# Attention and expert layer on eight cores: scores in fp32 on 32-row groups of the array, in place of bfloat16 parts gathered through memory

## The chip, the cores and the metric

The kernel runs on all eight cores of one Trainium2 chip; one program, each core with its own share of the queries. The time is the device time in microseconds of the slowest core. TensorE's granted clock is given as a share of full speed (2.4 GHz; the lower level is 1.2 GHz, a share of 0.5). PE is TensorE, DVE VectorE, ACT ScalarE, POOL GpSimd, SP SyncE, which here issues all DMAs.

## What is computed

X is 2048 rows of 256. Two steps, each with a layer norm ahead and the input added behind:

```python
# attention: 16 heads of 16
Q = (X @ Wq.T + bq).reshape(B, S, H, d_head) * scale      # K alike; V without scale
scores = jnp.where(causal, einsum('bqhd,bkhd->bhqk', Q, K), -inf)
out = einsum('bhqk,bkhd->bqhd', softmax(scores), V) @ Wo.T + bo
# experts: 8 of 256 x 256, the two highest of 8 logits, softmax of those two as gates
out = sum over e of gate[..., e] * (x @ We[e] + be[e])
```

## The kernel before

Core c owns the queries c, c + 8, c + 16 and so on: 256 of them (`NQ`), in two blocks (`QB`) of 128. Every core computes keys and values for all 2048 rows, in four chunks of 512 (`NC`, `CW`); a key tile is 128 keys. Since queries of a core are eight apart, block 0 needs the first 8 key tiles and block 1 all 16, and the causal edge runs through the last 8 tiles of each.

*The order.* `schedule()` writes one list, `ORDER`, by hand; each engine walks it and takes the items that are its own: `moments`/`norm` (layer norm, DVE with a power on POOL), `T`/`TQ` (transposes of x), `K`, `Q`, `V` (projections, fp32, 128x128 weights), `M` (maxima), `turn` (maxima to where scores can use them), `S` and `PV` (a unit's scores and values), `D`, `B` (sums and their reciprocals), `W3`, `W` (output projection), `T2`, `L`, `gexp`, `gate`, `GT`, `GB`, `E` (the experts). PE's results go to PSUM: projections ahead of the first unit through a ring of four banks (the two `ST` buffers), `M` and the small items of the stream through three banks (`M_RING`), scores through the two `ST` buffers of two banks each, values through one bank `OB`, late experts through a ring of five.

*Scores by parts.* Keys and queries are split into three bf16 parts each (high, middle, low). `split_high` (ACT, L683) takes the high part, `split_rest` (DVE, L830) the remainder, `split_middle` (ACT, L691) and `low` (POOL, L967) the other two. SP stores them to memory (L418) and `gather_queries` (L397) and `gather_keys` (L406) bring them back so that the 16 features of a head lie six times beneath each other in `Qo` and `Ko`: three copies of the high part, two of the middle, one of the low one (`RUNS`). One matmul over 96 + 3 rows then gives the six products that matter, with three rows of `Ko` at one (L388) against three rows of `Qo` that hold the negative maximum in three bf16 parts.

*Maxima.* A softmax needs each query's maximum before the exp. `M` items compute scores with 32 queries of four heads as weights (four column groups of the array, L509) against 256 or 512 keys; DVE reduces the bank (L869; L874 with the causal mask added, and a read of its accumulator). `fold` takes the last maximum, POOL's `split_maxima` splits it, `turn` transposes it on PE (L520), and ACT's `place_maxima` (L699) writes it into `Qo`.

*Units.* A unit (`UNITS`) is one query block, four heads and two key tiles: eight bf16 matmuls of up to 128 columns (L605), then exp on ACT (L732, or L729 twice for an edge unit), for edge units a mask on POOL (L985, L986), then eight fp32 matmuls of values on four column groups (L626), three units later (`PV_LAG`). There are 48 units, 16 full ones and 32 edge units, whose widths fall from 128 to 16 queries. `first_query` gives the columns left out. Counted over all units the scores stream 34,816 columns of one head and 128 keys.

The experts' weights are loaded into the memory of `xT` once all its readers are done (L442). `WARM_UP` matmuls on zeroes (L635) run while x is loaded.

Of the kernel before, what the change touches and what calls it, by code (L numbers as in the profile page):

```python
# [12 lines left out]
P = 128  # L30
# [8 lines left out]
BIG = 3e38  # L39
# [8 lines left out]
QB = NQ // P  # L48
HG = 4
NG = H // HG  # L50
HF = H // FC
BQ = P // HG
SB = P // BQ
KB = BQ * CORES
EDGE = P // CORES
VW = 32
NP = NG // 2
PARTS = 3


RUNS = [(0, 3, 0), (1, 2, 3), (2, 1, 5)]
TERMS = sum(copies for _, copies, _ in RUNS)
SR = TERMS * DH
SX = SR + PARTS
# [3 lines left out]
PV_LAG = 3  # L68
P_SLOTS = 4
K_SLOTS = 4  # L70
R_SLOTS = 3
# [5 lines left out]
LAST_UNIT = {(qb, g): max(n for n, u in enumerate(UNITS) if u[:2] == (qb, g)) for qb in range(QB) for g in range(NG)}  # L77

# [23 lines left out]
EDGE_UNITS = [n for n in range(NU) if has_edge(n)]  # L102


def maxima(qb, g, blocks=range(SB)):

    return [("M", g, b, c) for b in (SB * qb + x for x in blocks) for c in range(KB * (b + 1) // CW + (b + 1) * KB % CW // KB)]
# [10 lines left out]
def cuts(c):  # L118
    return [("cut", c, f) for f in range(FC)]


def middles(c):
    return [("mid", c, f) for f in range(FC)]


# [4 lines left out]
def spread(at, items, first, last):  # L130

    for n, item in enumerate(items):
        at[first + n * (last - first + 1) // len(items)].append(item)


def schedule():

    order = [("moments", CHUNK_JOBS[0]), ("moments", OWN_JOB), ("norm", CHUNK_JOBS[0]), ("norm", OWN_JOB)]  # L150
    order += transposes(0) + [("TQ",), ("moments", CHUNK_JOBS[1]), ("norm", CHUNK_JOBS[1])] + keys(0) + cuts(0)
    order += [("Q", 0), ("cut", 0)] + transposes(1) + middles(0) + [("Q", 1), ("cut", 1), ("mid", 0), ("mid", 1)]
    order += [("moments", CHUNK_JOBS[2])] + keys(1) + cuts(1) + middles(1) + [("norm", CHUNK_JOBS[2])] + values_of(0)[:1]
    near = [m for g in range(NG) for m in maxima(0, g, range(0, 2))]
    far = [m for g in range(NG) for m in maxima(0, g, range(2, SB))]
    order += [("moments", CHUNK_JOBS[3])] + values_of(0)[1:] + [("norm", CHUNK_JOBS[3])] + values_of(1)[:1] + transposes(2)
    order += values_of(1)[1:] + keys(2)[:1] + near[:3] + keys(2)[1:] + near[3:6] + cuts(2) + values_of(2)[:1] + near[6:]
    order += transposes(3) + middles(2) + far[:1] + keys(3)[:1] + far[1:4] + keys(3)[1:] + far[4:6] + cuts(3) + values_of(2)[1:]
    order += far[6:8] + [("turn", 0, 0)] + far[8:9] + middles(3) + values_of(3)[:1] + far[9:12] + [("turn", 0, 1)]

    at = [[] for _ in range(NU)]
    at[0] += values_of(3)[1:] + far[12:14]
    at[1] += far[14:]
    for g in range(2, NG):
        at[3 * g - 3].append(("turn", 0, g))
    early = [[m for m in maxima(1, g) if m[3] < NC - 1] for g in range(NG)]
    late = [[m for m in maxima(1, g) if m[3] == NC - 1] for g in range(NG)]
    for g, (start, end) in enumerate([(2, 8), (9, 18), (19, 27), (28, 35)]):
        spread(at, early[g] + late[g], start, end)
        at[end + 3].append(("turn", 1, g))  # L170
# [46 lines left out]
def build_program(nc, X, Xq, WqT, WkT, WvT, WoT, bq, bk, bv, bo, Wr, We, be, ident, sumsel, trimask, edgemask, out):  # L217
    ctx = ExitStack()
    with ctx:
# [141 lines left out]
        def _(sp):  # L361
# [21 lines left out]
            for c in range(2, NC):  # L383
                load_x(c)
# [685 lines left out]
```

## Time and profile before

| | |
|---|---|
| median of 3 runs | 178.06 us (175.99 to 179.1) |
| profiled execution, slowest core | span 177.8 us (all cores: 170.2 to 177.8) |
| around the span | 178.06 - 177.8, some 0.3 us |
| TensorE matmul busy | 135.3 us, 76% |
| VectorE, ScalarE, GpSimd busy | 100.5, 70.3, 61.5 us |
| granted clock of TensorE, mean | 0.903 |

A span runs from the first to the last instruction of a core. Busy is the union of an engine's instructions; a matmul's record lasts until its results are out, while the next may already stream.

### The profile page before, as it was taken

How to read it: one execution, taken by the hardware profiler on the slowest of the kernel's cores; microseconds unless marked ns; L12 is line 12 of the kernel's file. 1: busy time of each engine (PE TensorE's matmuls, PEld its weight loads, DVE VectorE, ACT ScalarE, POOL GpSimd, SP SyncE). 2: the span in 40 equal slices, each digit the busy share in tenths (PEclk: the TensorE clock that was granted, in tenths of full speed). 3: DMA queues.
4: the chain of work that ended last, by engine and by line, in shares of the span. 5: the costliest groups of instructions: out<-in, count | busy, mean ns of one | idle time of the engine just before them, and what ended most of it. 6: DMA issues, size and time to landing. Idle time of an engine off the chain costs nothing.

```text
span 177.8 us, 4452 instructions; the slowest of 8 cores (170.2 to 177.8 us)
## 1 busy us (share of the span) xinstructions
PE 135.3 (76%) x1780; PEld 88.7 (50%) x1780; DVE 100.5 (57%) x291; ACT 70.3 (40%) x142; POOL 61.5 (35%) x133
## 2 busy tenths in 40 slices
PE   3839999900000999799695559999999999998993
PEld 1235657600000353365353437676676587776771
DVE  5396469680000395856494616777978831135893
ACT  2032765410000043267453424673855777710100
POOL 2212086590000005466853806236155063441000
PEclk9965999996555599999999957999999999999999
DMA  4799999159971199989699960000000000000000
GB/s 137 211 263 255 191 194 266 28 116 164 126 206 63 52 194 166 241 160 186 192 186 178 266 209 0 4 4 0 4 4 4 0 4 4 7 0 4 18 11 30
DMA packets 15001, 19.31 MB, mean 109 GB/s; under 512 B 2077, under 2 KB 13989, under 8 KB 14117
## 3 DMA queue, kind: packets, MB, share of 16 engines
q1 hardware_dynamic: 14981, 19.03, 48.4%
q8 instruction: 14, 0.23, 0.5%
q14 instruction: 6, 0.05, 0.1%
HBM read 13.13 MB, written 3.80 MB: 95 GB/s over the span
## 4 chain that ended last, share of the span: by engine, by line
PE 50%; DMA 29%; DVE 6%; issue 5%; ACT 4%; SPq 3%; POOL 3%; DVEq 0%; ACTq 0%
DMA Ko<-k_parts 15%; PE OB L626 10%; PE ST L605 8%; PE ST L482 7%; PE ST L561 6%; PE MB L509 6%; DMA k_parts<-parts_k 5%; DMA q_parts<-parts_q 4%; DMA xq<-in_Xq 4%; PE MB L533 2%; POOL parts_k L967 2%; DVE pm L869 2%; PE OB L561 2%; PE ST L465 1%; PE MB L528 1%
## 5 line engine op out<-in xcount | busy, mean ns | idle before, releaser
L509 PE MATMUL MB<-Ko,Qo 128*32 128x512 bf16 (+1 forms) x320 | 26.9, 374 | 27.0 <-DMA Ko<-k_parts 22.9
L869 DVE TENSOR_REDUCE pm<-MB 128x1 f32<-128x512 f32 x48 | 31.6, 686 | 13.8 <-PE MB L509 13.6
L874 DVE CUSTOM_DVE_ANT_0 junk<-MB,tri 128x256 bf16<-128x256 f32 (+1 forms) x32 | 17.2, 552 | 30.6 <-PE MB L509 30.5
L729 ACT ACTIVATE x_sb<-ST 128x512 f32<-128x512 f32 (+3 forms) x64 | 22.8, 408 | 21.4 <-PE ST L605 20.7
L626 PE MATMUL OB<-x_sb,Vg 128*32 128x128 f32 (+7 forms) x768 | 25.6, 252 | 1.6 <-issue 1.3
L605 PE MATMUL ST<-Qo,Ko 128*128 128x128 bf16 (+7 forms) x384 | 25.3, 208 | 0.7 <-issue 0.7
L509 PEld LDWEIGHTS MB<-Ko,Qo 128*32 128x32 bf16 x320 | 8.5, 98 | 34.4 <-issue 31.1
L605 PEld LDWEIGHTS ST<-Qo,Ko 128*128 128x128 bf16 x384 | 20.4, 102 | 9.4 <-issue 7.6
L985 POOL TENSOR_SCALAR x_sb<-x_sb 128x128 f32<-128x128 f32 x32 | 16.8, 526 | 20.0 <-ACT x_sb L729 19.6
L967 POOL TENSOR_TENSOR parts_k<-rest,parts_k 128x512 bf16<-128x512 f32 x8 | 9.1, 1155 | 34.9 <-ACT parts_k L691 34.9
L732 ACT ACTIVATE x_sb<-ST 128x1024 f32<-128x1024 f32 x16 | 16.2, 1024 | 7.4 <-PE ST L605 7.2
L626 PEld LDWEIGHTS OB<-x_sb,Vg 128*32 128x32 f32 x768 | 16.0, 111 | 5.6 <-issue 2.2
L683 ACT ACTIVATE parts_k<-ST,bqk 128x512 bf16<-128x512 f32 x8 | 5.5, 686 | 33.6 <-PE ST L482 33.6
L482 PE MATMUL ST<-xT,wk 128*128 128x512 f32 x32 | 18.0, 701 | 0.5 <-ACT xT L672 0.5
L986 POOL TENSOR_TENSOR x_sb<-x_sb,edge 128x128 f32<-128x128 f32 x32 | 14.6, 455 | 2.7
L960 POOL TENSOR_TENSOR rs<-ve,neg_half 128x4 f32<-128x4 f32 (+2 forms) x7 | 5.9, 843 | 22.4 <-DVE ve L783 22.4
L491 PE MATMUL ST<-wv,xT 128*128 128x256 f32 x56 | 13.2, 385 | 0.0
L561 PE MATMUL ST<-xT 128*128 128x256 f32 x48 | 12.0, 387 | 0.0
L491 PEld LDWEIGHTS ST<-wv,xT 128*128 128x128 f32 x56 | 10.3, 190 | 2.6 <-issue 1.4
L482 PEld LDWEIGHTS ST<-xT,wk 128*128 128x128 f32 x32 | 6.7, 224 | 8.6 <-issue 8.5
L561 PEld LDWEIGHTS ST<-xT 128*128 128x128 f32 x48 | 8.7, 190 | 1.3
L465 PE MATMUL ST<-id_f,x_sb 128*128 128x128 f32 x32 | 5.1, 313 | 4.1 <-ACT x_sb L654 3.6
(102 smaller groups left out, 156.7 us busy)
## 6 DMA issues: line engine op xcount, KB each, us to landing
k_parts<-parts_k SPq DMA_DIRECT2D x8, 384.0 KB, 8.9
Ko<-k_parts SPq DMA_DIRECT2D x8, 384.0 KB, 7.7
Ko<-ones SPq DMA_DIRECT2D x1, 2048.0 KB, 19.7
Ko<-k_parts SPq DMA_DIRECT2D x8, 256.0 KB, 8.4
xT<-in_We SPq DMA_DIRECT2D x8, 256.0 KB, 9.7
x_sb<-in_X SPq DMA_DIRECT2D x3, 512.0 KB, 8.2
Ko<-k_parts SPq DMA_DIRECT2D x8, 128.0 KB, 9.6
x_sb<-in_X SPq DMA_DIRECT2D x2, 256.0 KB, 2.9
```

Source lines behind the costliest of these rows:

```text
L482: last = nc.tensor.matmul(bank, wk[:, a, P * f:P * (f + 1)], xT[:, a, CW * c:CW * (c + 1)], start=(a == 0), stop=(a == FC - 1))
L491: last = nc.tensor.matmul(bank[:, D * t:D * (t + 1)], xT[:, a, row:row + P], wv[:, a, :], start=(a == 0), stop=(a == FC - 1))
L509: last = nc.tensor.matmul(bank[BQ * j:BQ * (j + 1), 0:w], Qo[:, (HG * g + j) % HF, f, BQ * b:BQ * (b + 1)], Ko[:, c, HG * g + j, 0:w], sta ...
L561: last = nc.tensor.matmul(bank[:, 0:F], xT2[:, qb, a, :], we_sb[:, a, F * e:F * (e + 1)], start=(a == 0), stop=(a == FC - 1))
L605: last = nc.tensor.matmul(ST[n % 2][:, k, j, 0:P - q0], Ko[:, (kt + k) // TC, h, row:row + P], Qo[:, h % HF, h // HF, P * qb + q0:P * (qb ...
L626: last = nc.tensor.matmul(OB[VW * j:VW * (j + 1), q0:P], Vg[:, kt + k, slot_of(g, j), :], probs[:, n % P_SLOTS, k, j, 0:P - q0], start=(kt ...
L729: last = nc.scalar.activation(probs[:, n % P_SLOTS, k, :, 0:w], ST[n % 2][:, k, :, 0:w], ACT.Exp, scale=SCALE)
L732: last = nc.scalar.activation(probs[:, n % P_SLOTS, :, :, :], ST[n % 2][:, :, :, :], ACT.Exp, scale=SCALE)
L869: nc.vector.tensor_reduce(first, bank[:, 0:w], AX.X, ALU.max).then_inc(read_dve, 1)
L874: nc.vector.tensor_tensor_reduce(out=junk[:, k % M_RING, 0:w], in0=bank[:, 0:w], in1=tri[:, CW - w:CW], scale=1.0, scalar=NEG, op0=ALU.add ...
L985: link(nc.gpsimd.tensor_scalar(block_, block_, BIG, None, ALU.min))
L986: nc.gpsimd.tensor_tensor(block_, block_, edge[:, :, :], ALU.mult).then_inc(mask_done, 1)
```

## The change

Keys and queries stay in fp32 and in the layout that the projections give: 128 features, eight heads, on 128 partitions. 32 partitions hold two heads (`HP`). `KT` is the keys as they come. `Qm` holds the queries twice, each copy with the features of the other head of its pair set to zero (ACT writes both, by a scale of one or zero per partition). A matmul on one group of 32 rows (`RW`), at tile position (32 r, 0), gives the scores of two heads: weights 32 x 128 keys, moving 32 x 2w columns, fp32. There are four row groups (`RG`).

- A unit is now (`qb`, `f`, `kt`, `rho`): the two row groups 2 `rho` and 2 `rho` + 1, again four heads and two key tiles, each row group with a PSUM bank of its own. Its scores are four bf16 matmuls that put the negative maxima down (ones against `Mx`, the three parts in three of 32 rows), for edge units four bf16 matmuls of 32 columns that add the causal mask, and four fp32 matmuls of up to 256 columns. 48 units, 16 of them full, as before.
- An `M` item is one fp32 matmul: 64 queries of two heads (128 weight columns) against 512 keys; 80 items in the order of row groups 2, 3, 0, 1, mostly two at a time between units. All are 512 keys wide.
- `turn` is two transposes of 128 columns per half of the heads and block, four turns in all; `D` and `B` serve two groups of four heads at once, four of each.
- The parts, the stores to memory, the gathers, the rows of ones in `Ko` and POOL's masks of the exps go. Values read the exps of a head at every second element.
- The order is written anew: the first norm ahead of the own queries' statistics, keys 1, values 0 and half of values 1 ahead of unit 0, chunks 2 and 3 among the first units. `PV_LAG` is 2, `WARM_UP` 24 on a small zeroed tile. The experts' weights have memory of their own and are loaded behind x. Biases come in one packed tensor.

```diff
-RUNS = [(0, 3, 0), (1, 2, 3), (2, 1, 5)]
-SX = SR + PARTS
+RG = 4
+RW = P // RG
+HP = RW // DH
+MQ = CW // CORES
+MB_ = P // MQ
-PV_LAG = 3
+PV_LAG = 2
-WARM_UP = 14
+WARM_UP = 24
-UNITS = [(qb, g, kt) for qb in range(QB) for g in range(NG) for kt in range(0, SB * 2 * (qb + 1), 2)]
+UNITS = [(qb, f, kt, rho) for qb in range(QB) for f in range(FC) for kt in range(0, NT * (qb + 1) // QB, 2)
+         for rho in range(2)]
...
+def maxima(qb, f, chunks=range(NC)):
+    return [("M", f, r, p, c) for c in chunks for p in range(MB_ * qb, MB_ * (qb + 1)) if c <= p for r in (2, 3, 0, 1)]
...
     def schedule():
+    order = [("moments", CHUNK_JOBS[0]), ("norm", CHUNK_JOBS[0]), ("moments", OWN_JOB)] + transposes(0)
+    order += [("norm", OWN_JOB)] + keys(0)[:1] + [("moments", CHUNK_JOBS[1]), ("TQ",)] + keys(0)[1:]
+    order += [("norm", CHUNK_JOBS[1]), ("Q", 0), ("Q", 1)]
+    m00, m01 = maxima(0, 0), maxima(0, 1)
+    order += m00[:3] + transposes(1) + m00[3:5] + keys(1)[:1] + m00[5:8] + values_of(0)[:1] + keys(1)[1:]
+    order += [("moments", CHUNK_JOBS[2])] + m00[8:11] + values_of(0)[1:] + m00[11:] + [("norm", CHUNK_JOBS[2])]
+    order += m01[:2] + values_of(1)[:1] + m01[2:4] + [("turn", 0, 0)] + m01[4:6]
+    for n, items in [(0, values_of(1)[1:]), (1, transposes(2)), (2, keys(2)[:1]), (3, keys(2)[1:]),
+                     (4, values_of(2)[:1]), (5, values_of(2)[1:]), (6, transposes(3)),
+                     (8, keys(3)[:1]), (9, keys(3)[1:]), (11, values_of(3)[:1]), (13, values_of(3)[1:])]:
+        at[n] += items
+    for k in range(len(early) // 2):
+        at[[4, 5, 6, 7, 8, 9, 10, 10, 11, 12, 12, 13, 13, 14][k]] += early[2 * k:2 * k + 2]
+    at[15] += late[0:2]
+    at[15].append(("turn", 1, 0))
+    for k in range(1, len(late) // 2):
+        at[15 + k] += late[2 * k:2 * k + 2]
+    at[31].append(("turn", 1, 1))
+    for n, e in [(38, 0), (41, 1), (44, 2)]:
+        at[n].append(("E", 0, e))
...
+        Qm = sb("Qm", [P, FC, NQ, HP])
+        KT = sb("KT", [P, FC, S])
+        Mx = sb("Mx", [P, FC, NQ, HP], BF16)
+        probs = sb("probs", [P, P_SLOTS, 2, 2, P, HP])
+        we_sb = sb("we_sb", [P, FC, E * F])
...
+                    last = nc.tensor.matmul(bank, Qm[RW * r:RW * (r + 1), f, MQ * p:MQ * (p + 1), :].rearrange("a q h -> a (q h)"),
+                                            KT[RW * r:RW * (r + 1), f, CW * c:CW * (c + 1)], start=True, stop=True,
+                                            tile_position=(RW * r, 0))
...
             def scores(n):
+                groups = [(b, RW * (2 * rho + b)) for b in range(2)]
+                for k in range(2):
+                    q0 = first_query(n, k)
+                    for b, row in groups:
+                        nc.tensor.matmul(banked(b, k, P - q0), ones[row:row + RW, :],
+                                         Mx[row:row + RW, f, P * qb + q0:P * (qb + 1), :].rearrange("a q h -> a (q h)"), start=(k == 0), stop=False,
+                                         tile_position=(row, 0), skip_group_check=True)
+                if has_edge(n):
+                    for k in range(2):
+                        for b, row in groups:
+                            nc.tensor.matmul(banked(b, k, EDGE), edge[row:row + RW, 0:P],
+                                             edge[row:row + RW, P:P + EDGE].unsqueeze(2).broadcast_to([RW, EDGE, HP]),
+                                             start=False, stop=False, tile_position=(row, 0), skip_group_check=True)
+                for k in range(2):
+                    q0 = first_query(n, k)
+                    for b, row in groups:
+                        last = nc.tensor.matmul(banked(b, k, P - q0), KT[row:row + RW, f, P * (kt + k):P * (kt + k + 1)],
+                                                Qm[row:row + RW, f, P * qb + q0:P * (qb + 1), :].rearrange("a q h -> a (q h)"), start=False,
+                                                stop=(k == 1), tile_position=(row, 0), skip_group_check=True)
+                last.then_inc(st_ready, 1)
...
             def values(n):
+                        last = nc.tensor.matmul(OB[VW * j:VW * (j + 1), P * rho + q0:P * (rho + 1)],
+                                                Vg[:, kt + k, slot_of(g, j), :], probs[:, n % P_SLOTS, k, j // HP, 0:P - q0, j % HP],
...
             def copy_out(item):
+                    for h in range(HP):
+                        last = nc.scalar.activation(Qm[:, f, :, h], bank[:, 0:NQ], ACT.Identity,
+                                                    bias=bq_v[:, HP * f + h:HP * f + h + 1], scale=half[:, h:h + 1])
...
+                    nc.scalar.activation(KT[:, f, CW * c:CW * (c + 1)], bank, ACT.Identity, bias=bk_v[:, f:f + 1],
+                                         scale=1.0).then_inc(copied, 1)
...
+                nc.scalar.activation(Mx[:, f, P * qb:P * (qb + 1), :].rearrange("p q h -> p (q h)"),
+                                     bank_of(item)[:, 0:HP * P], ACT.Copy).then_inc(read_act, 1)
```

## Rows read from the trace of the kernel before

**Rows 1.** The head of the page: span, then busy time of each engine.
```profile
span 177.8 us, 4452 instructions; the slowest of 8 cores (170.2 to 177.8 us)
...
PE 135.3 (76%) x1780; PEld 88.7 (50%) x1780; DVE 100.5 (57%) x291; ACT 70.3 (40%) x142; POOL 61.5 (35%) x133
```

**Rows 2.** Windows: stretch in us, its length, busy us (instructions) of each engine, granted clock, DMA.
```profile
9.00:21.00 12.00, 9.29 (x32) 6.07 (x32) 8.45 (x34) 4.91 (x9) 1.87 (x3) 0.72 1.01 240
...
34.00:57.50 23.50, 1.91 (x5) 0.58 (x4) 4.97 (x8) 1.28 (x2) 5.71 (x12) 0.65 0.67 128
...
105.00:158.00 53.00, 52.06 (x1116) 37.33 (x1114) 32.77 (x95) 33.81 (x67) 22.30 (x53) 0.96 0.01 4
```

**Rows 3.** The chain that ended last, early part: start us, us, what.
```profile
26.03 7.70 DMA q_parts<-parts_q
...
36.84 20.59 DMA Ko<-k_parts
...
78.52 9.65 DMA k_parts<-parts_k
...
89.03 6.96 DMA Ko<-k_parts
```

**Rows 4.** The timeline of TensorE, start of the units: start us, us, what.
```profile
79.11 0.59 PE L605 MATMUL ST<-Qo,Ko 128*128 128x128 bf16 x8
79.54 1.95 PE L491 MATMUL MB<-wv,xT 128*128 128x256 f32 x8
81.42 0.51 PE L509 MATMUL MB<-Ko,Qo 128*32 128x512 bf16 x8
81.86 0.49 PE L605 MATMUL ST<-Qo,Ko 128*128 128x96 bf16 x8
82.28 0.74 PE L509 MATMUL MB<-Ko,Qo 128*32 128x512 bf16 x8
```

**Rows 5.** The same chain: pieces of TensorE's work, early and late.
```profile
14.51 4.95 PE ST L482 x8
...
66.86 1.96 PE ST L482 x4
...
149.64 1.06 PE MB L561 x4
150.70 0.45 PE ST L605 x8
151.15 0.57 PE OB L626 x16
151.72 0.53 PE ST L605 x8
...
160.17 0.47 PE MB L533 x2
...
166.53 0.54 PE MB L548 x4
...
169.76 1.73 PE ST L561 x8
```

**Rows 6.** Groups by line (shapes kept apart): busy us, mean ns of one, idle before.
```profile
L509 PE MATMUL MB<-Ko,Qo 128*32 128x512 bf16 (+1 forms) x320 | 26.9, 374 | 27.0 <-DMA Ko<-k_parts 22.9
L869 DVE TENSOR_REDUCE pm<-MB 128x1 f32<-128x512 f32 x48 | 31.6, 686 | 13.8 <-PE MB L509 13.6
...
L605 PE MATMUL ST<-Qo,Ko 128*128 128x128 bf16 (+7 forms) x384 | 25.3, 208 | 0.7 <-issue 0.7
...
L874 DVE CUSTOM_DVE_ANT_0 junk<-MB,tri 128x512 bf16<-128x512 f32 x16 | 11.0, 686 | 6.1 <-PE MB L509 6.1
...
L874 DVE CUSTOM_DVE_ANT_0 junk<-MB,tri 128x256 bf16<-128x256 f32 x16 | 6.7, 419 | 24.5 <-PE MB L509 24.4
```

**Rows 7.** The timeline of all engines, the first 12 us.
```profile
1.22 1.76 DVE L815 MEMSET Qo<- 128x2048 uint32 x1 [1.22 <-PEq L1062]
...
5.78 1.02 POOL L960 TENSOR_TENSOR rs<-ve,neg_half 128x4 f32<-128x4 f32 x1 [3.81 <-DVE ve L783]
...
8.57 0.75 DVE L778 BATCH_NORM_STATS2 st<-xq 128x6 f32<-128x256 f32 x2 [2.87 <-DMA xq<-in_Xq]
...
11.71 1.94 PE L465 MATMUL ST<-id_f,x_sb 128*128 128x128 f32 x8 [3.58 <-ACT x_sb L654]
```

More of the change, by code:

```diff
@@ L115, in keys @@
     return [("K", c, f) for f in range(FC)]
[L118 to L123, printed above, removed]
 def values_of(c):
     return [("V", c, n) for n in range(TC // 2)]
-def spread(at, items, first, last):
-    for n, item in enumerate(items):
-        at[first + n * (last - first + 1) // len(items)].append(item)
 def schedule():
[L150 to L159, printed above, removed]
-    at = [[] for _ in range(NU)]
[L162 to L170, printed above, removed]
-    for (qb, g), n in LAST_UNIT.items():
@@ new lines, in schedule @@
+    at[0] += m01[6:8]
+    at[1] += m01[8:10]
+    at[2] += m01[10:]
+    at[5].append(("turn", 0, 1))
+    early, late = maxima(1, 0), maxima(1, 1)
+    for k in range(len(early) // 2):
[5 more added lines that the diff above has]
+    at[31].append(("turn", 1, 1))
+    for (qb, f), n in LAST_UNIT.items():
@@ L536, in result @@
                     qb = item[1]
-                    pe.wait_ge(at_ready, NP * (qb + 1))
-                    last = nc.tensor.matmul(bank[:, 0:D], at[:, qb, NP - 1, :], wo[:, NP - 1, :], start=False, stop=True)
+                    pe.wait_ge(at_ready, FC * (qb + 1))
+                    last = nc.tensor.matmul(bank[:, 0:D], at[:, qb, FC - 1, :], wo[:, FC - 1, :], start=False, stop=True)
                 elif item[0] == "T2":
@@ L746, in _ @@
                 elif item[0] == "PV":
-                    for (qb, g), end in LAST_UNIT.items():
+                    for (qb, f), end in LAST_UNIT.items():
                         if end == item[1]:
-                            read_sums(qb, g)
+                            read_sums(qb, f)
                 elif item[0] == "turn":
@@ new lines, in stream @@
+                    n = NORMED.index(item)
+                    if n == 0:
+                        dve.wait_ge(vec_loaded, 16)
+                    else:
+                        dve.wait_ge(at_ready, n)
+                    for s in range(2):
+                        last = nc.vector.scalar_tensor_tensor(raw[:, s, :], O_sb[:, qb, f, s, :], half[:, s:s + 1],
+                                                              bank[:, 0:P], ALU.mult, ALU.mult)
+                        if s == 0:
+                            step(last)
@@ L1053, in masks @@
     def masks(core):
-        i = np.arange(P)[:, None] % BQ
-        seen = np.arange(KB)[None, :] <= CORES * i + core
-        tri = np.concatenate([np.zeros((P, CW - KB)), np.where(seen, 0.0, NEG)], 1).astype(np.float32)
-        near = np.where(np.arange(P)[:, None] <= CORES * np.arange(EDGE)[None, :] + core, 1.0, 0.0)
+        i = np.arange(P)[:, None] // HP
+        tri = np.where(np.arange(CW)[None, :] <= CORES * i + core, 0.0, NEG).astype(np.float32)
+        i = np.arange(P)[:, None] % RW
+        unseen = np.where((i < EDGE) & (np.arange(P)[None, :] > CORES * i + core), NEG, 0.0)
+        edge = np.concatenate([unseen, np.where(i == np.arange(EDGE)[None, :], 1.0, 0.0)], 1).astype(np.float32)
+        return {"trimask": tri, "edgemask": edge}
         edge = np.repeat(near[:, None, :], 2 * HG, 1).astype(np.float32)
```

496 lines of the change are left out of this document (186 added, 310 removed).

## The prediction

> **What bounds the kernel now.** I read the head of the page first [rows 1]: TensorE is busy for 135.3 of 177.8 us, VectorE 100.5, ScalarE 70.3, GpSimd 61.5. TensorE leads by far, yet it idles for 42.4 us, so the next question is where. The windows [rows 2] answer: 21.6 us of it lie between 34 and 57.5 us, and from 105 to 158 us only 0.9 of 53. So there are two regimes: an early one in which TensorE waits, and a late one in which it is the bound. The chain of waits [rows 3] names what it waits for: the queries' parts go to memory (7.70 us), then parts of queries and keys come back (20.59 us), and once more for the last chunk (9.65 and 6.96 us). The first unit of scores starts at 79.1 us [rows 4].
>
> The profiled execution spans 177.8 us on its slowest core; the median of the three times is 178.06 us, so 0.3 us lies around the span and I predict on the span. The least change that a measurement of this kernel can tell from none is about 2%: 174.5 to 181.6 us.
>
> **The prices** come from the chain in order of time, whose pieces follow each other without overlap [rows 5]. An fp32 matmul is two records. Eight records of 128x256 take 1.73 us: 0.216 us a record, 0.432 us a matmul, 1.69 ns a column. Eight bf16 score matmuls of 128 columns take 0.45 us: 0.44 ns a column. So fp32 costs 3.8 times as much per column. Behind another kind of work the scores cost 0.53 instead of 0.45, and four fp32 records 1.06 instead of 0.86: I take 0.1 us for a change of kind and 0.1 for a first fp32 weight load that nothing hides. With 8 moving columns an fp32 record still takes 0.54/4 = 0.135 us: a floor.
>
> **Do groups of the array run side by side?** For column groups the rows say yes: 16 records of 128 fp32 columns with values take 0.57 us [rows 5] where 16 x 0.108 = 1.73 would be due one by one, three at a time. Row groups the trace doesn't show. The bounds are full pairing (half of the serial price) and none; the column groups are the nearest rows, so I take full pairing and keep the other end as a rival. The Trainium skill, "TensorE: Matmul & The Clock Gate", Part 3, says that matmuls on 32 rows in distinct row groups run together, and gives 3.07 times the rate for four of them at 512 columns; by that efficiency, as an estimate, the 64 us of fp32 below would be 83, and the sum would end near 207 us. The column groups of this trace agree with the rule's first half.
>
> **The change, part by part.**
>
> 1. *Scores.* Before: 25.3 us busy on the page [rows 6], in which each of 48 units counts some 0.07 us of drain that overlaps the next work (0.49 us long, but the next begins after 0.42 [rows 4]): 22 us. After: a full unit (16 of them) has four fp32 matmuls of 256 columns, two at a time, 0.864; four bf16 ones for the maxima, two at a time, 0.225; a change of kind 0.1: 1.19, together 19.0 us. The 32 edge units come in sets of four with widths from 128 to 16 queries: fp32 0.43 + 0.38 + 0.32 + 0.27 + 4 x 0.27 (the floor, twice 0.135) = 2.5; maxima 4.5 x 0.113 = 0.5; masks 8 slots of about 0.04 = 0.3; changes of kind 0.4. A set takes 3.7 us, eight sets 29.5. Total 48.5: **+26.5**.
>
> 2. *Maxima.* Before: 26.9 us busy [rows 6], less 0.07 to 0.1 of drain for each of some 40 groups (0.51 long, next after 0.44 [rows 4]): 23.5. After: 80 matmuls of 512 fp32 columns, 0.864 each alone. They come mostly in twos on different row groups: 40 pairs of 0.864 + 0.1 + 0.1 = 1.06 are 42 us; where scores follow in the same kind of tile, the change of kind falls away, some 3 us: 39. **+15.5**. VectorE takes 0.686 us to empty a bank [rows 6], 1.4 a pair; a unit beside it gives TensorE 1.2 + 0.57 more, so with units under way TensorE stays the bound.
>
> 3. *Smaller work of TensorE.* 8 transposes of maxima for 32, four broadcasts of reciprocals (L533, 0.47 each [rows 5]) for eight: **-2.5**. Warm-up of 24 matmuls for 14: it starts 1.5 us sooner, since the memset ahead of it, now 1.76 us [rows 7], covers an eighth of the bytes; it ends before the first transpose can start. **+2** busy, 0 on the path. Clock: the granted clock is 0.72 from 9 to 21 us and 0.65 from 34 to 57.5 [rows 2], and eight records of the keys' matmul take 4.95 us there against 1.96 for four later [rows 5]; without the gaps that gives back **-2.5**.
>
> 4. *The round trip and the passes.* Ten stores and 27 gathers go, with ten subtractions of VectorE, 20 passes of ScalarE and ten of GpSimd; ScalarE gets eight copies of keys and four of queries. Its exps keep number and width. GpSimd's masks leave the path of the edge units: their values wait for the exp alone. VectorE gains 16 edge reductions of 0.686 for 0.419 us [rows 6], 4.3 us, against its ten passes. None of it nears TensorE's sum. Of the moved DMAs, the experts' weights are issued after x and no longer wait for the last copies: nobody needs them before unit 38. The masks move ahead of x's last chunks, which delays these by little; unit 0 and VectorE's first maximum now wait for them. New wait: scores wait once for the bf16 mask; GpSimd, which makes it, has the next chunk's power queued behind that DMA.
>
> *Idle time left.* (a) Start: today VectorE's statistics of the own queries wait for their load until 8.57, ahead of the first norm, and the first transpose starts at 11.71, though the power was ready at 6.8 [rows 7]. The change norms chunk 0 first: after the power the same steps take some 1.9 us, so the transpose comes at about 8.8. Idle: 1.5 ahead of the warm-up, 2 among copies. (b) Before unit 0: VectorE has 18 maxima (0.72 each with the edge ones' second step) and two norm jobs of about 5.5, 24 us, against 19 of TensorE work from about 18 us on: 3 us of waiting, unit 0 at about 39. (c) Four turns of maxima (fold, four small GpSimd passes, transpose, copy; some 2 us each, partly covered): 3. Behind a turn the whole next block of scores is queued. (d) The last block's norm chain and the tail: 1.5 + 2.7. Together 13.5 us, against 42.4.
>
> **Sum.** Busy 135.3 + 26.5 + 15.5 - 2.5 + 2 - 2.5 = 174.3; idle 13.5; **188 us**, 6% slower. The gap of 29 us goes, and about 40 us of matmul time come for it on the engine that bounds the rest.
>
> **Rivals.**
> - *Maxima beneath scores* (not slower). In the second half, pairs of maxima on groups 0, 1 stand ahead of scores on groups 2, 3 and the other way round, in the same kind of tile. If four groups stream together, some 17 pairs lose 0.7 us each: -12, **176 us**. For it: four column groups fit into one piece of 0.57 us. Against: weights of 128 fp32 columns for all four. It decides from about nine hidden pairs on (188 - 6.4 = 181.6).
> - *Weights one after another.* If the loads of two row groups don't overlap, an edge unit takes 8 fp32 records at the floor, 8 x 0.135, 8 bf16 ones at 0.04 and 0.1: 1.5 us, 32 of them 48 for 29.5: **206 us**. The floor is in the rows; that two groups share it is unseen. The Trainium skill, same page, "LDWEIGHTS", says that a load is priced by its columns, not by its contraction rows, so 32 rows save nothing there; the record with 8 moving columns agrees that something other than moving columns is paid.
> - *No pairing.* Scores 34,816 columns x (1.69 + 0.44 ns) = 74, with 11 for floors, masks and changes of kind; maxima 80 x 0.96 = 77; 162 against 87.5: **about 262 us**.
> - *Faster still.* As the first rival, with maxima three at a time ahead of unit 0 and no turn waits: below 174.5.
>
> **How the numbers follow.** Forecast as summed (182 to 196) 0.50; maxima beneath scores (173 to 181) 0.20; weights one after another, or fp32 dearer in some other way (196 to 210) 0.17; no pairing 0.05; faster still 0.08. The range 174 to 208 leaves out the last two and a little of the third. Faster by over 2%: 0.08 and a fifth of the second case, 0.12; within 2%: 0.20 (the rest of that case and the low end of the first); slower: 0.68.
>
> **What would show it.** Right: no gap of TensorE between 34 and 57 us, unit 0 near 39 us, a full unit's scores about 1.2 us, an edge unit's 0.5 to 1.2, a pair of maxima about 1.0; TensorE busy about 174 us, over 90% of the span. Wrong: full units near 2.2 us (no pairing), the narrowest edge units at 1.2 us or more (weights), scores starting while maxima still stream (beneath), VectorE above 80% in the second half, values above 0.57 because they now read every second element, or a granted clock below 1 after 12 us.

## The result and the profile after

| | before | after |
|---|---|---|
| median, us | 177.03 (4 runs beside it) | 215.77 (210.04 to 221.21, 4 runs) |
| ratio | | 1.190, 95% interval 1.176 to 1.204 |
| profiled execution: time, span, us | [rows 1] | 210.75, 208.4 |
| TensorE busy, us | 135.3 | 196.1 |

The change made the kernel 19% slower, three times the 6% of the forecast, and beyond the end of its range (208). The comparison uses runs in which neither half of the chip was disturbed, 210.0 and 210.8 us of the four.

The head of the page of the kernel after, as in [rows 1]:

```profile
span 208.4 us, 4515 instructions; the slowest of 8 cores (202.8 to 208.4 us)
PE 196.1 (94%) x1918; PEld 121.6 (58%) x1918; DVE 92.3 (44%) x268; ACT 62.8 (30%) x126; POOL 17.4 (8%) x44
PE   7689999999999998989979999999899999999694
PEclk9969999859999999976985699999555559999998
```

TensorE is busy nearly throughout. Look at the last two lines, each of 40 slices of 5.2 us: in slices 29 to 33 the granted clock is 0.5 while TensorE is busy for 80% and more. The windows of core 2, the slowest, columns as in [rows 2], put numbers to it:

```profile
34.00:57.50 23.50, 23.10 (x187) 13.82 (x182) 14.33 (x44) 7.90 (x17) 5.97 (x19) 0.85 0.00 1
60.00:90.00 30.00, 29.23 (x336) 18.02 (x332) 12.01 (x22) 10.20 (x25) 0.00 (x0) 1.00 0.01 2
90.00:120.00 30.00, 27.71 (x260) 16.21 (x257) 12.79 (x29) 6.74 (x13) 0.87 (x4) 0.72 0.01 1
120.00:144.00 24.00, 24.00 (x384) 15.76 (x383) 16.00 (x42) 9.54 (x18) 1.20 (x4) 1.00 0.01 2
144.00:172.00 28.00, 27.48 (x259) 17.25 (x250) 3.33 (x17) 8.94 (x15) 0.23 (x1) 0.53 0.00 1
```

The 1.9 us of TensorE work between 34 and 57.5 us [rows 2] have become 23.1: the gap is gone. But from 144 to 172 us TensorE is busy for 27.48 of 28 us, nearly all of it at 1.2 GHz, where the kernel before had 0.96 from 105 to 158 us [rows 2]. The same unit at either clock, from the timeline of core 2 (start, length, line, operation, shape, count), first at 2.4 and then at 1.2 GHz:

```profile
125.43 0.39 PE L491 MATMUL ST<-Mx,ones 32*128 32x256 bf16 x4
125.66 1.03 PE L504 MATMUL ST<-Qm,KT 32*128 32x256 f32 x8
126.61 0.67 PE L525 MATMUL OB<-probs,Vg 128*32 128x128 f32 x16
127.21 0.70 PE L389 MATMUL MB<-KT,Qm 32*128 32x512 f32 x2
127.22 0.39 PE L491 MATMUL ST<-Mx,ones 32*128 32x256 bf16 x4
127.45 0.60 PE L504 MATMUL ST<-Qm,KT 32*128 32x256 f32 x4
127.74 0.59 PE L389 MATMUL MB<-KT,Qm 32*128 32x512 f32 x2
127.89 0.59 PE L504 MATMUL ST<-Qm,KT 32*128 32x256 f32 x4
128.41 0.66 PE L525 MATMUL OB<-probs,Vg 128*32 128x128 f32 x16
...
151.73 0.61 PE L491 MATMUL ST<-Mx,ones 32*128 32x256 bf16 x4
152.13 1.92 PE L504 MATMUL ST<-Qm,KT 32*128 32x256 f32 x8
153.97 1.08 PE L525 MATMUL OB<-probs,Vg 128*32 128x128 f32 x16
154.99 0.61 PE L491 MATMUL ST<-Mx,ones 32*128 32x256 bf16 x4
```

From start to start, the scores of the first unit take 126.61 - 125.43 = 1.18 us and its values 0.60; at 1.2 GHz 2.24 and 1.02. The second unit shows maxima (L389) of one pair of row groups starting and ending inside the scores of the other. How the low stretch of core 2 begins:

```profile
144.62 0.22 PE L491 MATMUL ST<-Mx,ones 32*128 32x64 bf16 x4
...
144.74 0.61 PE L504 MATMUL ST<-Qm,KT 32*128 32x64 f32 x8
145.28 0.42 PE L525 MATMUL OB<-probs,Vg 128*32 128x64 f32 x16
145.63 0.39 PE L397 MATMUL MB<-id_b,mparts 128*128 128x128 bf16 x2
146.54 0.61 PE L491 MATMUL ST<-Mx,ones 32*128 32x256 bf16 x4 [0.52 <-ACTq L592]
```

Two things stand there: the narrowest units with masks, and the turn of the last maxima (L397) with a pause of 0.52 us behind it. The granted clock fell at 145.6 us, 0.4 us ahead of the pause, and stayed down for 27.3 us, in which core 2 worked almost only on full units. All eight cores have such a stretch, 23.9 to 37.5 us long, beginning at 141 to 147 us. So two questions: why does the clock stay down while TensorE is hardly ever idle, and what lowers it?

### The profile page after: what moved, and what is told of

Read it like the earlier page. It is cut to its first block, busy times and chain, and to the rows that moved or that the text cites. A ratio compares the mean times of both kernels' runs of the same rounds, so it can differ in the third digit from the quotient of the medians.

```text
span 208.4 us, 4515 instructions; the slowest of 8 cores (202.8 to 208.4 us)
## 1 busy us (share of the span) xinstructions
PE 196.1 (94%) x1918; PEld 121.6 (58%) x1918; DVE 92.3 (44%) x268; ACT 62.8 (30%) x126; POOL 17.4 (8%) x44
## 4 chain that ended last, share of the span: by engine, by line
PE 62%; issue 27%; DVE 5%; DMA 2%; ACT 2%; POOL 1%; POOLq 0%; SPq 0%; DVEq 0%; ACTq 0%
PE MB L389 17%; PE ST L504 10%; PE OB L525 7%; PE MB L375 6%; PE ST L366 4%; PE MB L366 4%; PE ST L441 3%; PE ST L491 2%; DMA x_sb<-in_X 2%; PE ST L375 2%; PE MB L349 1%; DVE junk L756 1%; DVE pm L751 1%; PE ST L349 1%; PE MB L450 1%
## 5 line engine op out<-in xcount | busy, mean ns | idle before, releaser
L389 PE MATMUL MB<-KT,Qm 32*128 32x512 f32 x160 | 54.0, 694 | 2.2 <-DVE pm L756 1.2
L504 PE MATMUL ST<-Qm,KT 32*128 32x256 f32 (+7 forms) x384 | 53.4, 402 | 0.0
L504 PEld LDWEIGHTS ST<-Qm,KT 32*128 32x128 f32 x384 | 36.9, 224 | 3.3
L621 ACT ACTIVATE probs<-ST 128x512 f32<-128x512 f32 (+3 forms) x64 | 22.8, 408 | 44.6 <-PE ST L504 44.6
L525 PE MATMUL OB<-probs,Vg 128*32 128x128 f32 (+7 forms) x768 | 28.8, 273 | 0.0
L756 DVE CUSTOM_DVE_ANT_0 junk<-MB,tri 128x512 bf16<-128x512 f32 x32 | 20.9, 689 | 13.4 <-PE MB L389 13.2
L389 PEld LDWEIGHTS MB<-KT,Qm 32*128 32x128 f32 x160 | 15.9, 197 | 17.7 <-issue 7.8
L525 PEld LDWEIGHTS OB<-probs,Vg 128*32 128x32 f32 x768 | 17.6, 119 | 14.4 <-issue 13.1
L623 ACT ACTIVATE probs<-ST 128x1024 f32<-128x1024 f32 x16 | 16.4, 1024 | 31.8 <-PE ST L504 31.8
L491 PE MATMUL ST<-Mx,ones 32*128 32x256 bf16 (+3 forms) x192 | 19.3, 276 | 1.0 <-ACTq L592 1.0
L491 PEld LDWEIGHTS ST<-Mx,ones 32*128 32x128 bf16 x192 | 6.8, 96 | 11.1 <-issue 8.8
L498 PE MATMUL ST<-edge 32*128 32x32 bf16 x128 | 7.6, 174 | 0.0
```

The source lines that it names most:

```text
L389: last = nc.tensor.matmul(bank, Qm[RW * r:RW * (r + 1), f, MQ * p:MQ * (p + 1), :].rearrange("a q h -> a (q h)"), KT[RW * r:RW * (r + 1), ...
L491: nc.tensor.matmul(banked(b, k, P - q0), ones[row:row + RW, :], Mx[row:row + RW, f, P * qb + q0:P * (qb + 1), :].rearrange("a q h -> a (q ...
L498: nc.tensor.matmul(banked(b, k, EDGE), edge[row:row + RW, 0:P], edge[row:row + RW, P:P + EDGE].unsqueeze(2).broadcast_to([RW, EDGE, HP]), ...
L504: last = nc.tensor.matmul(banked(b, k, P - q0), KT[row:row + RW, f, P * (kt + k):P * (kt + k + 1)], Qm[row:row + RW, f, P * qb + q0:P * (q ...
L525: last = nc.tensor.matmul(OB[VW * j:VW * (j + 1), P * rho + q0:P * (rho + 1)], Vg[:, kt + k, slot_of(g, j), :], probs[:, n % P_SLOTS, k, j ...
L621: last = nc.scalar.activation(out_[:, k, :, 0:w], in_[:, k, :, 0:w], ACT.Exp, scale=SCALE)
```

## The experiments

### What the forms of matmul do to the clock

`forms` holds matmuls alone: 50 to 400 of one form in a row, then 14 full units, with full-array stretches between them.

> Matmuls alone, on all eight cores, after one load: no attention, no experts (the output is X itself). TensorE runs stretches of one kind each, with 128x128 fp32 matmuls of 256 columns between them: (1) fp32 on two row groups in turn, 100 of them; (2) fp32 on four row groups, 200; (3) fp32 on one row group, 50; (4) fp32 on four column groups, 128 columns, 400; (5) the unit of the changed kernel without a single wait: 4 bf16 and 4 fp32 matmuls on two row groups, then 8 on four column groups, 14 times. Theory A (the clock follows how much of the array works): full matmuls keep the granted clock at 1, stretches 1, 3 and 5 fall to 0.5 although TensorE never waits, stretch 2 keeps 1; at clock 1 a pair costs 0.43 us, so stretch 1 takes 21.6 us at 1 and up to 43 at 0.5, stretch 2 takes 21.6, stretch 3 21.6 to 43. Rival B (the clock falls because TensorE waits for exps and for banks): no stretch here falls, since nothing waits. Rival C (fp32 itself lowers it): the full fp32 stretches fall too.

Timeline of core 7 (an fp32 matmul is two records):

```profile
34.30 21.85 PE L47 MATMUL B<-x 32*128 32x256 f32 x200
...
73.55 21.86 PE L47 MATMUL B<-x 32*128 32x256 f32 x400
...
112.81 38.65 PE L47 MATMUL B<-x 32*128 32x256 f32 x100
```

100 matmuls on two row groups take 21.85 us, 0.437 a pair; 200 on four take 21.86. So both two and four groups run fully side by side. The Trainium skill ("TensorE: Matmul & The Clock Gate", Part 3) gives 3.07 times the rate for four at 512 columns; here, at 256 fp32 columns, 200 x 0.432 [rows 5] / 21.86 = 3.95 was measured. Fifty matmuls on one group fell to 1.2 GHz, with no wait anywhere. Two and four groups, columns, and the kernel's full unit (1.76 us) all stayed at 2.4 GHz. Of these forms only one row group by itself lowers the clock, and the change uses its row groups mostly in twos.

`forms2` starts units at 1.2 GHz, gives them zeros, or makes them narrow:

> Matmuls alone, the same sequence on every core, no waits after the first; the output is the input's rows, nothing of the reference is computed. Stretches in order: full array; 14 full units as in the changed kernel (4 bf16 on two row groups, 4 fp32 on two row groups, 8 fp32 on four column groups); 50 matmuls on one row group; 16 units directly behind them; full array; 16 units whose moving operands are zero as in the kernel (every second column of the scores, all but 32 columns of the maxima, half of the values' weights); full array; 20 units 32 queries wide, then 16 full ones. Theory D (two row groups and values hold the high clock but don't raise it): the 14 units at 1.76 us each (2.4 GHz), the one-group stretch ends at 1.2 GHz, and the 16 units behind it stay there, 3.5 us each, 56 us together. Rival 'the units are no burden' (the clock in the changed kernel fell for waits alone and stays low for something else): the 16 units come back to 1.76 us each after a few us. Theory Z (operands full of zeros lower the clock): the 16 units with zeros fall to 3.5 us each. Theory E (narrow edge units lower it): the clock falls within the 20 narrow units; under D the 16 full ones behind them then stay low.

Windows of core 7: 14 units; one row group; 16 units behind it; units with zeros; 20 narrow units; 16 full units behind those.

```profile
31.00:54.00 23.00, 23.00 (x368) 15.18 (x364) 0.00 (x0) 0.00 (x0) 0.00 (x0) 1.00 0.01 1
55.00:92.00 37.00, 37.00 (x96) 28.81 (x96) 0.00 (x0) 0.00 (x0) 0.00 (x0) 0.55 0.00 0
98.00:144.00 46.00, 46.00 (x398) 27.64 (x396) 0.00 (x0) 0.00 (x0) 0.00 (x0) 0.50 0.00 1
...
165.00:191.00 26.00, 26.00 (x418) 17.12 (x418) 0.00 (x0) 0.00 (x0) 0.00 (x0) 1.00 0.01 2
...
206.00:232.00 26.00, 26.00 (x532) 22.82 (x530) 0.00 (x0) 0.00 (x0) 0.00 (x0) 0.56 0.01 3
234.00:280.00 46.00, 46.00 (x396) 27.70 (x394) 0.00 (x0) 0.00 (x0) 0.00 (x0) 0.50 0.01 1
```

This answers the first question. The same kind of unit ran 23 us at 1.00 and 46 us at 0.50, TensorE without a gap each time: the units keep the clock that they find. Full-array matmuls from 146 us on bring it back (1.00 from 147.5 us). The zeros change nothing. Units 32 queries wide fell to 1.2 GHz with no wait near them, and the full units behind them stayed there.

`forms3` adds waits, `forms4` other widths:

> Matmuls alone as in forms2, but with waits: at 19 places TensorE waits for a pass of ScalarE over 512 columns (about 0.6 us with the signals, an estimate from the pauses of 0.5 to 0.65 us around the last turn in the changed kernel). Order: full array and a wait; 12 full units; 6 times one unit and a wait; 14 units; full array; 12 times one unit (128 and 32 queries wide in turn) and a wait; 14 units; 50 matmuls on one row group, 10 on the full array, 14 units. Theory B (the waits lower the clock, the units then hold what they find): the clock falls in the stretches with a wait each, and the 14 units behind stay at 1.2 GHz, 3.5 us each. Theory D without B: no fall in the stretches with waits, 1.76 us a unit in all of them. The last stretch tells how little full-array work raises the clock: if 10 full matmuls do, the last 14 units take 1.76 us each, else 3.5.

> Matmuls alone, nothing of the reference computed: units of one width each, 20 of 96 queries, 24 of 64, 24 of 48, 24 of 16, each behind 40 full-array matmuls; then 50 on one row group, 10 full-array, 4 units, 20 full-array (4.4 us at 2.4 GHz, 8.7 at 1.2), 10 units. Theory N (the narrower the units, the less of the array's time they stream, and below some width the clock falls): 96 holds 2.4 GHz, 16 falls as 32 did; 64 or 48 lies between, I expect 64 to hold and 48 to fall. Rival (only the turn and its pauses lower it, the 32-wide stretch was a case by itself): all hold but 16. The last part: 20 full-array matmuls bring the clock back, and the 10 units behind take 1.76 us each.

In forms3, six full units with a wait of 0.72 us behind each stayed at 2.4 GHz, 1.76 us a unit and as much in the 14 behind (51.8 to 95.5 us on core 0). But the kernel has one full-array fp32 matmul ahead of each of these waits, and such matmuls raise the clock, so this shows that a unit, a full-array matmul and a wait together hold it, and not that a wait by itself does no harm. With the same matmul and wait behind each unit, but every second unit 32 queries wide, the clock fell (at 119.9 us on core 0). Ten full-array matmuls behind the row-group stretch did bring it back (1.00 from 253 to 262 us on core 0). In forms4, with no waits, units of 96, 64 and 48 queries stayed at 2.4 GHz and those of 16 fell; windows of core 0 inside the four stretches:

```profile
29.00:55.00 26.00, 26.00 (x491) 19.23 (x491) 0.00 (x0) 0.00 (x0) 0.00 (x0) 1.00 0.01 2
75.00:90.00 15.00, 15.00 (x356) 11.98 (x354) 0.00 (x0) 0.00 (x0) 0.00 (x0) 1.00 0.01 2
138.00:150.00 12.00, 12.00 (x192) 10.27 (x190) 0.00 (x0) 0.00 (x0) 0.00 (x0) 1.00 0.01 3
180.00:196.00 16.00, 16.00 (x236) 14.20 (x235) 0.00 (x0) 0.00 (x0) 0.00 (x0) 0.50 0.01 2
```

### Raising the clock inside the kernel

Each unit of `keep1` gets one full-array matmul of zeros ahead of its values, of `keep3` three; in `burst` one unit gets 36:

```
+ for _ in range(36):                  # keep1: 1, keep3: 3, ahead of every unit's values but the first
+     if n == 34:
+         nc.tensor.matmul(OB[:, 2 * P:4 * P], zeros[:, 0:P], zeros[:, 0:2 * P], start=False, stop=True, ...)
  for k in range(2): ... nc.tensor.matmul(OB[...], Vg[...], probs[...])
```

> The changed kernel with one bf16 matmul of 256 columns of zeroes on the full 128x128 array ahead of each unit's values (into unused columns of the values' bank). Theory A: a little full-array work keeps the clock at 1 or nearer to it; each costs 0.11 us and up to 0.1 for the change of kind, 47 of them 5 to 10 us; if all 51 us at the low clock come back this gives 25 us, so 190 to 197 us; if one is not enough, 212 to 218. Rivals B and C: only the cost shows, 213 to 220 us.

> The same with three such matmuls in each unit: cost 0.33 + 0.1 us each, 20 us in all. Theory A: clock at 1 throughout the units, 203 to 208 us. Rivals B and C: the clock of the units without maxima stays at 0.5 and the kernel takes 228 to 235 us.

> The changed kernel with 36 full-array bf16 matmuls of 256 columns of zeros ahead of the values of unit 34 (3.9 us of TensorE at 2.4 GHz, 7.8 at 1.2). They add nothing to the result. Theory D: behind them the clock is 1, and the 13 units left take 1.7 us each: some 20 us less at 1.2 GHz, net 12 to 16 us faster than the changed kernel, 195 to 200 us on the slowest core. Rival 'the units themselves can't hold the clock': back at 1.2 GHz within a few units, and a time 4 to 8 us above the changed kernel's.

keep1 took 235 to 238 us, keep3 229 to 238: spread thin, the zeros did not raise the clock on every core. In keep1 five cores even had one low stretch of 61.4 us, longer than any of the changed kernel, and no run shows why. Yet four of keep3's cores had no low stretch of 20 us and more after 145 us; core 5 spanned 206.1 us at a mean clock of 0.983, of which 47 x 0.43 = 20 us are the zeros (151.36 to 151.79 us is one set of three). In one burst they raise it. The timeline of core 0 of burst, around them:

```profile
146.35 1.92 PE L504 MATMUL ST<-Qm,KT 32*128 32x256 f32 x8
148.19 1.08 PE L529 MATMUL OB<-probs,Vg 128*32 128x128 f32 x16
...
152.63 5.39 PE L523 MATMUL OB<-zeros 128*128 128x256 bf16 x36
157.95 0.67 PE L529 MATMUL OB<-probs,Vg 128*32 128x128 f32 x16
158.55 0.39 PE L491 MATMUL ST<-Mx,ones 32*128 32x256 bf16 x4
158.78 1.03 PE L504 MATMUL ST<-Qm,KT 32*128 32x256 f32 x8
```

Scores drop from 1.92 to 1.03 us and stay there: 1.00 from 158 to 188 us. The stretch is 17.1 or 20.5 us long on every core, and six of eight spanned 201 to 206 us. But by the metric the burst gained nothing: the median of the slowest core is 212.0 (1.20 of before, interval 1.19 to 1.21). The slowest of the profiled execution, core 2, had three low stretches between 41 and 120 us as well. My 195 to 200 was too low.

### The order of the units, and the same work at two clocks

`mix` moves units only:

```
- for kt in range(0, NT * (qb + 1) // QB, 2)
+ for kt in (range(0, NT // QB, 2) if qb == 0 else (0, 8, 2, 10, 4, 12, 6, 14))
```

> The changed kernel with one thing moved: in the second half the units with masks (128 to 16 queries wide) alternate with the full ones, instead of standing all eight behind the eight full ones. No work is added or taken away. Theory D with narrow units as what lowers the clock (20 units 32 queries wide did so in the matmuls alone): the clock no longer falls ahead of the last block, or falls for less than 10 us instead of 27; 10 to 14 us faster than the changed kernel, 196 to 202 us. Rival (the drop came from the pauses around the turn of the maxima, which are the same here): the long stretch at 1.2 GHz stays, 208 to 216 us.

> As mix, with 36 full-array bf16 matmuls of zeros ahead of the values of units 16 and 34 (3.9 us of TensorE each at 2.4 GHz). If the order alone holds the clock, they cost their 8 us: 8 us above mix. If the clock still falls behind the second block, the one ahead of unit 16 gives back up to 5 us of the low stretch of the third block: about as mix. The stretch from the burst at unit 34 to the end is at 2.4 GHz on every core by theory D.

mix took 216.7 us (214.2 to 248.1), as the changed kernel: the order alone doesn't settle it. But its profiled execution has what decides the question of the forecast. Spans and mean clocks by core:

```profile
core 1: 211.8 us, clock 0.847
core 2: 188.0 us, clock 0.973
...
core 4: 189.0 us, clock 0.964
```

Cores 2 and 4 had no long low stretch. The windows of core 1, then core 2:

```profile
120.00:137.00 17.00, 17.00 (x276) 11.11 (x274) 11.07 (x36) 6.64 (x14) 1.43 (x5) 1.00 0.01 2
137.00:192.00 55.00, 54.48 (x537) 36.54 (x536) 3.96 (x14) 15.41 (x29) 0.00 (x0) 0.51 0.00 1
...
120.00:137.00 17.00, 17.00 (x274) 11.19 (x270) 11.43 (x37) 6.84 (x14) 1.43 (x5) 1.00 0.01 2
137.00:192.00 55.00, 46.11 (x622) 33.60 (x614) 16.54 (x56) 16.51 (x34) 0.56 (x1) 0.99 0.02 6
```

From 120 to 137 us they agree within four records of any engine. Then one runs at 0.51 and the other at 0.99, and the second ends 23.8 us sooner. Its span, 188.0 us, is the forecast. The first scores behind the turn, core 1, then core 2:

```profile
137.68 0.60 PE L491 MATMUL ST<-Mx,ones 32*128 32x256 bf16 x4 [0.52 <-ACTq L592]
138.09 1.91 PE L504 MATMUL ST<-Qm,KT 32*128 32x256 f32 x8
...
138.17 0.39 PE L491 MATMUL ST<-Mx,ones 32*128 32x256 bf16 x4 [0.52 <-ACTq L592]
138.40 1.03 PE L504 MATMUL ST<-Qm,KT 32*128 32x256 f32 x8
```

Both had the same narrow units ahead of it and the same pause of 0.52 us; the clock of core 1 fell at 137.7 us, that of core 2 didn't.

mixburst took 217.4 us (213.9 to 219.5), 0.7 above mix where the zeros cost 8; seven of its cores were below 207.

### Less fp32, four row groups at once

`mbf` gives the maxima bf16 copies of queries and keys; `pairs` puts units in twos, so that scores on all four row groups stand together, and the first of two waits until the exps of both units before are done:

```
- last = nc.tensor.matmul(bank, Qm[RW * r:...], KT[RW * r:...], ...)      # in mbf
+ last = nc.tensor.matmul(bank, Qb[RW * r:...], Kb[RW * r:...], ...)
- order.append(("S", n)); order.append(("PV", n - PV_LAG))                # in pairs
+ order += [("S", n), ("S", n + 1)]; order += [("PV", n - 2), ("PV", n - 1)]
```

> The maxima alone on bf16 copies of queries and keys (ScalarE makes them as second passes over the projections), scores as in the changed kernel. The maxima's 80 matmuls, 34.6 us of TensorE if paired, become 8.6 if paired: 26 us less at 2.4 GHz. Theory D with the drop at the end of the maxima: the pure units from there on run at 1.2 GHz all the same, some 180 to 190 us in all. Rival 'too much fp32 lowers the clock': with less of it the stretch at 1.2 GHz goes as well, 160 to 170 us, faster than before the change. VectorE's reductions (0.69 us a bank, 1.4 a pair) become the limit ahead of unit 0, which comes no earlier than 36 us.

> The changed kernel with its units issued in twos: scores of groups 0, 1, then of groups 2, 3, then both units' values; the first waits until the exps of both units before are done. All four row groups can stream at once. Theory A: the two units' scores take about 1.1 us together instead of 2.2, the clock stays at 1 more often; but the exps (1.02 us each) no longer lie beside scores, so a pair of full units takes 1.1 + 2.05 + 0.2 = 3.3 us against 3.46 at clock 1 and 6.4 at 0.5 in the changed kernel: 185 to 200 us. Rival B (waits lower the clock): TensorE waits 0.9 us in each pair of units, so the clock falls as much or more, 215 us or over.

> Maxima on bf16 copies, units mixed as in mix, and the 36 matmuls of zeros ahead of the values of units 8, 16 and 34. Theory D: the 92 us at 1.2 GHz of the run with bf16 maxima go, save some 20 in the narrow units of the first half; 26 us of fp32 maxima gone, 12 us of zeros added: 175 to 185 us, the first version near the kernel before. Rival (with the maxima short, nothing in the units keeps the clock up, however they are ordered): low stretches of 40 us and more stay, 195 us and more.

> As mbfmix, with the units in twos: scores of both pairs of row groups, then the values of the two before. Four row groups with fp32 matmuls next to each other then stream together: per two full units 0.9 us less of TensorE at best (200 matmuls of four row groups took as long as 100 of two). 165 to 180 us by theory D. Rival: TensorE then waits for the exps (1.1 us a unit on ScalarE) and the pairs give nothing, 180 us and more.

mbf took 26 us of TensorE's fp32 work away (by the estimate) and was no faster, 221.5 us. A window of its core 1:

```profile
95.00:185.00 90.00, 88.82 (x827) 56.64 (x828) 24.12 (x67) 26.31 (x43) 1.43 (x5) 0.50 0.01 1
```

It is busy for 88.8 of 90 us at 1.2 GHz; "too much fp32 lowers the clock" is refuted. That the fp32 maxima bring the clock back in the changed kernel fits, but is not shown by itself: on core 2 of that kernel the clock fell at 91.0 us and was at 1.00 from 120 to 144, here it fell at 91.3 and stayed down to 187; but mbf also changes where TensorE waits for VectorE (1.37 us at 93.8). pairs took 206.8 us (202.9 to 213.6) with fewer us of TensorE (188.7 busy for 196.1). On core 0 the clock was still low under full units (94 to 125 us and 152 to 166), but there the scores of two of them took 2.66 us together (155.76 to 158.42) instead of 2 x 2.24. mbfmix, with the units mixed and three bursts of zeros, 199.8 (199.5 to 205.4); mbfmp, with twos as well, 192.9 (189.5 to 203.4), and with a clock of 1.00 from 128 to 180 us on core 2. Both lie above what I expected, 175 to 185 and 165 to 180.

### What sets the stretch off

`wide64` and `wide0` compute scores and maxima for at least 64, and for all 128 queries of a unit; the exp reads those that it read before, and the values stay narrow. `turn29` moves the last turn:

```
+ def first_scored(n, k): return min(first_query(n, k), 64)              # wide0: 0
- q0 = first_query(n, k)
+ q0 = first_scored(n, k)                                               # for L491 and L504
- at[31].append(("turn", 1, 1))
+ at[29].append(("turn", 1, 1))                                         # turn29, mixturn
```

> The changed kernel, but no scores and maxima of less than 64 queries: the 14 units of each half-set below that width write 64, of which the exp reads those that it read before. Adds work of some 2 us at 2.4 GHz. Theory N with a fall below 64: the low stretch of 27 us is gone or shorter on most cores, 198 to 206 us. Rival (the values, still narrow, and the pauses are enough for the fall): the stretch stays, 212 to 220 us.

> As wide64, but every unit with masks computes its scores and maxima for all 128 queries: 9 us more of TensorE at 2.4 GHz, worked out as 8 sets of 4 units at 1.19 us for 3.7. Theory N: no long stretch at 1.2 GHz from unit 16 on, most cores at 195 to 200 us although the kernel does more, the slowest at up to 205. Rival as for wide64: 220 to 228 us.

> The changed kernel with the last turn of maxima two units earlier, behind unit 29 instead of 31; its maxima are complete by then. Nothing else moves. The pause of 0.5 us ahead of unit 32 goes. Rival (the pause lowers the clock): the stretch of 24 to 37 us at 1.2 GHz goes on most cores, 196 to 202 us. Theory N (the narrow units do it, the pause is small change): as the changed kernel, 208 to 216 us, with the long stretch on most cores.

> Units mixed as in mix, and the last turn behind unit 29 as in turn29. Nothing added. In mix two cores of eight were without the long stretch at 1.2 GHz and spanned 188.0 and 189.0 us. If narrow units and pause act together, it goes on most cores here: most spans 187 to 192 us, the median of the slowest core 192 to 200. Rival (neither the order nor the pause decides): as mix, 212 to 218 us.

> All that helped together: maxima on bf16 copies, units mixed and in twos, matmuls of zeros ahead of the values of units 8, 16 and 34, no scores under 64 queries. Against the run without the last of these (189.5 to 203 us): the two low stretches between 91 and 128 us shrink, 182 to 188 us by theory N, still above the kernel before, whose scores and maxima are all bf16. Rival (the low stretches there come from waits for VectorE's reductions): no change, 189 to 193 us.

| profiled execution | cores without a low stretch of 20 us and more after 135 us | their spans, us | the others' |
|---|---|---|---|
| after | 0 of 8 | | 202.8 to 208.4 |
| mix | 2 | 188.0, 189.0 | 205.9 to 211.8 |
| wide64 | 2 | 192.4, 192.3 | 208.4 to 214.6 |
| wide0 | 4 | 207.2 to 208.8 | 208.4 to 223.7 |
| turn29 | 0 | | 204.1 to 220.6 |
| mixturn | 0 | | 203.2 to 222.0 |

With all narrow scores gone (wide0) half the cores of the profiled execution hold the clock. Its four executions took 210.8 to 226.0 us, those of wide64 208.2 to 216.9. So the narrow scores seem to be part of what lowers it, but not all. turn29 (224.7) and mixturn (224.3) were slower than the changed kernel. The edit missed its aim: VectorE had not finished the maxima, and TensorE waited among the narrow units, 1.29 us on core 5:

```profile
142.29 0.27 PE L397 MATMUL MB<-id_b,mparts 128*128 128x128 bf16 x2 [1.29 <-POOL mparts L847]
```

So the pause was moved and lengthened, not removed. All eight cores had it, 1.28 or 1.29 us long, and their low stretches still differed from 27.3 to 58.0 us: the pause does not set their length. A kernel with no pause wasn't tried. bestw, all that helped together, took 194.0 us (189.4 to 202.0), seven of eight cores of its profiled execution at 181.8 to 185.5. The kernel before took 176.2 us at its fastest in that call: no version beat it.

## Why the prediction was wrong

Point by point:

- *Bound and gap*: right. 23.1 us of TensorE work between 34 and 57.5 us.
- *Scores*, 48.5 us forecast: right at 2.4 GHz. A full unit took 1.18 (1.19 forecast). From start to start of the records, L504, L491 and L498 sum to 50.4 us on core 2 of mix, which holds the clock; in the changed kernel's core 2 to 60.5. The narrowest unit's fp32 took 145.28 - 144.74 = 0.54 us, as the floor gave: "weights one after another" and "no pairing" fell.
- *Maxima*, 39 us: 31.9, so 7 less. Where two kinds of matmul interleave, start to start divides the time between them by chance, but together they are 81.9 us on core 2 of mix, for 87.5. The rival *beneath scores* happened, in part: look at 127.21 to 128.41 us above, where a pair of maxima and a unit's scores together take 1.20 us, as much as the scores alone.
- *Values*: forecast as unchanged, 22.4 us on core 2 of mix against 18.7 before (starts of L626, core 1). The full units averaged 0.59 for 0.50 us, 1.4 in all, and the edge units 0.41 for 0.33, 2.3 in all; why isn't shown.
- *Start*: the first transpose came at 10.38, not 8.8: the first half of x landed at 4.0 us, a quantity that I had not priced. Unit 0 at 40.3 (39 forecast).
- *Idle*, 13.5 us (its terms add up to 13.7): on core 2 the starts sum to 194.3 of 208.4, so 14.1.
- *Clock*, -2.5: **this is the step that failed.** I wrote that the low clock of [rows 2] lay in stretches with gaps and that "without the gaps that gives back -2.5". I took the clock to follow idleness, so that work without gaps needs no term for it. In the two windows that the term was read from the clock did rise, to 0.86 from 9 to 21 us and to 0.85 from 34 to 57.5; what had no term was the rest of the kernel. The runs show a TensorE that is hardly ever idle and stays at 1.2 GHz: units 46 us long at 0.50 in forms2, the changed kernel's 28 us at 0.53. On core 2 the low stretches after 39 us sum to 51 us; half of that, 25 us, is what they cost, and 208.4 - 25 = 183.

The sum's 174.3 us of TensorE and 13.5 of idle time are met almost to the digit by core 2 of mix, the same work with units in another order and no long low stretch: starts that sum to 175.2 us, 12.9 of idle, 188.0 us. There the missed terms (maxima -7.5, scores +1.9, values +3.7, the rest about +3) cancel, so its exactness is partly luck. The other 20 us are the clock, and every core of the changed kernel pays them.

The forecast did list a granted clock below 1 after 12 us as a sign that it was wrong, but gave it no price and no chance. A price was in reach: what the row-group forms take at 2.4 GHz, once more, at most.

The forecast's other estimate, 207 us, starts from 64 us of fp32 work, where its own terms add up to 68 (33.8 for scores, 34.6 for maxima).

**What is shown and what is open.** Shown: the units hold either clock (forms2); full-array work raises it (forms2, burst); long runs on one row group, and units 16 or 32 queries wide, lower it without any wait (forms, forms2, forms4), and zeros do not (forms2); that it is the clock that costs the 20 us (mix, burst). Not shown: whether a pause between full units lowers it, since forms3 has full-array matmuls beside its pauses. Open: what exactly sets off the stretch ahead of the last block. It begins among the narrow units, at the turn behind them or in the first full unit. The pause there is not needed, as on cores 1, 2, 4 and 7 of the changed kernel the clock fell 0.4 to 0.7 us before it; and narrow units and pause together are not enough, as core 2 of mix had both and kept its clock. Taking the narrow scores away freed half of the cores, mixing the order two of eight, and cores with the same program differ. The narrow values and the pause weren't taken away.

## What to carry to other kernels

Work on a part of the array can hold TensorE at 1.2 GHz although it is busy all the time, so a change from full-array to row-group matmuls needs a term for the clock, with its own chance: at most the time spent in such forms, once more. Read the granted clock beside the busy share, stretch by stretch and for each core; cores that run the same program at different clocks give the price for nothing. Removing work need not save time when the clock falls with it: mbf dropped some 26 us of fp32 work (an estimate) and took 221.5 us.

## What the runs showed of the hardware

- Four row groups with 256 fp32 columns run fully side by side: 200 matmuls in 21.86 us, and 100 on two groups in 21.85.
- The clock has a memory: the same full unit took 1.76 or 3.26 us (forms2), by the clock it found. 36 full-array bf16 matmuls of zeros, 5.39 us, turned it (burst).
- Each row group keeps its own order, not that of the whole queue: of two fp32 maxima, two records each, the first records started at 127.21 us and the second ones at 127.74, and scores on the other two row groups, later in the program, started at 127.22 and 127.45.
